# One early load of x, and TensorE products that nothing reads in the last chunks of a two-layer cross-attention kernel

**Profiler page.** The page is one execution under the profiler, slowest core; times in us unless marked ns, Lnnn a source line. Parts: engine busy times, 40 slices in busy tenths (PEclk is TensorE's granted clock), DMA queues, the critical chain, the costliest instruction groups (busy, mean ns, idle before and its releaser), DMA issues.

```text
span 450.9 us, 20290 instructions
## 1 busy us (share of the span) xinstructions
PE 379.4 (84%) x8885; PEld 275.3 (61%) x8885; DVE 294.8 (65%) x738; ACT 262.4 (58%) x459; POOL 139.9 (31%) x207
## 2 busy tenths in 40 slices
PE   3668497999698999899989999999898989685775
PEld 2336365666466676767667676667676677553664
DVE  5436458466956996689577966798389549716232
ACT  2467261765385768556775686477656765453452
POOL 7100245114620552046113621264047106302000
PEclk9957887799999999999999999999999999898568
DMA  6652404422253234332433343233411300131101
GB/s 189 206 169 84 108 30 133 135 63 86 87 151 108 102 81 147 103 119 68 136 98 125 98 119 107 76 113 93 127 47 64 109 1 28 52 92 48 51 3 47
DMA packets 43512, 42.88 MB, mean 95 GB/s; under 512 B 4745, under 2 KB 35929, under 8 KB 43425
## 3 DMA queue, kind: packets, MB, share of 16 engines
q1 hardware_dynamic: 41972, 39.87, 29.3%
q0 software_dynamic: 624, 1.26, 1.1%
q10 hardware_dynamic: 828, 0.46, 0.3%
HBM read 23.65 MB, written 17.83 MB: 92 GB/s over the span
## 4 chain that ended last, share of the span: by engine, by line
PE 49%; DVE 20%; ACT 10%; issue 8%; POOL 7%; DMA 5%; ACTq 1%; SPq 1%; DVEq 0%; POOLq 0%
PE dense L692 12%; PE dense L715 7%; DVE top L1014 6%; PE mixed L878 3%; PE key L848 3%; PE key L839 3%; PE dense L697 3%; PE mixed L886 3%; ACT probs L526 2%; DMA k_stack<-scratch_k 2%; PE side L911 2%; PE query L806 2%; PE query L798 2%; DVE k_part L1004 2%; ACT L526 2%
## 5 line engine op out<-in xcount | busy, mean ns | idle before, releaser
L1014 DVE TENSOR_REDUCE top<-query 128x8 f32<-128x1024 f32 (+1 forms) x96 | 117.1, 1220 | 54.8 <-PE query L806 38.3
L526 ACT ACTIVATE probs<-key 128x1024 f32<-128x1024 f32 x96 | 98.3, 1024 | 78.2 <-PE key L848 53.8
L465 POOL TENSOR_TENSOR top<-top 128x8 bf16<-128x8 f32 (+1 forms) x96 | 20.4, 214 | 170.9 <-DVE top L1014 169.6
L458 POOL TENSOR_TENSOR rstd_x<-var_eps_x,half 128x4 f32<-128x4 f32 x24 | 24.5, 1020 | 96.0 <-DVE var_eps_x L976 96.0
L848 PE MATMUL key<-top_row,spread 48*64 48x128 bf16 x1536 | 49.0, 227 | 4.0 <-ACT top_row L531 3.8
L878 PE MATMUL mixed<-probs,v 128*32 128x128 f32 x1024 | 42.1, 283 | 0.0
L839 PE MATMUL key<-q_stack,k_stack 48*64 48x128 f16 x1024 | 40.3, 221 | 0.0
L547 ACT COPY o_t<-mixed 128x256 f32<-128x256 f32 x96 | 35.4, 368 | 7.9 <-PE mixed L886 5.7
L848 PEld LDWEIGHTS key<-top_row,spread 48*64 48x64 bf16 x1536 | 33.9, 110 | 6.5 <-ACT probs L526 5.4
L692 PE MATMUL dense<-normed_ft,w 128*128 128x512 f32 x64 | 31.7, 619 | 5.2 <-ACT normed_ft L567 5.1
L715 PE MATMUL dense<-w,hidden 128*128 128x128 f32 x256 | 31.9, 279 | 2.8 <-DVE x L1047 2.2
(11 more groups left out here) (120 smaller groups left out, 782.0 us busy)
## 6 DMA issues: line engine op xcount, KB each, us to landing
k_stack<-scratch_k SPq DMA_DIRECT2D x64, 96.0 KB, 2.2
q_stack<-scratch_q SPq DMA_DIRECT2D x64, 96.0 KB
scratch_k<-k_part SPq DMA_DIRECT2D x8, 512.0 KB, 2.8
scratch_k<-k_part SPq DMA_DIRECT2D x16, 256.0 KB, 2.5
scratch_q<-q_part SPq DMA_DIRECT2D x16, 256.0 KB, 2.7
k_stack<-scratch_k SPq DMA_DIRECT2D x64, 48.0 KB
x_in<-in_x SPq DMA_DIRECT2D x8, 256.0 KB, 4.6
scratch_q<-q_part SPq DMA_DIRECT2D x16, 128.0 KB, 2.3
```

The source lines that it names most:

```text
L526: nc.scalar.activation(probs[u.number % 2][:].rearrange("p h q -> p (h q)"), key[:].rearrange("p h x -> p (h x)"), ACT.Exp, scale=SCALE).t ...
L1014: nc.vector.tensor_reduce(maxima, query[:].rearrange("p h x -> p (h x)").rearrange("p (a k) -> p a k", a=w), AX_X, ALU.max, negate=True).t ...
```

**Old kernel.**

| what | before |
|---|---|
| time, median of 3 (lowest to highest) | 455.7 us (455.4 to 456.06) |
| the profiled execution's own time | 452.7 us |
| its span | 450.9 us |
| mean granted TensorE clock, share of full speed | 0.93 |
| PE, DVE, ACT, POOL busy | 84%, 65%, 58%, 31% |
| issue of the x load of chunk 2 (L399) | 47.01 us from the span's start |
| x loads, from issue to landing, median | 4.6 us |
| granted clock in 410:415, 415:420, 420:425 us | 0.70, 0.84, 0.50 |
| granted clock in 425:430, 430:435, 435:440 us | 0.59, 0.75, 0.50 |
| one 64x512 bf16 product (L832), mean | 398 ns |
| an earlier pair of L692, at 384.37 us, where the clock was 1.00 | 1.13 us |

**Computes.**

```python
def _L0(x, context, ...):                    # 16 heads of 8, 64 tokens per batch, 64 batches
    qkv = (_ln(x, g1, be1) @ w_qkv + b_qkv)
    q, k_self, v_self = ...
    k_ctx, v_ctx = (context @ w_ckv + b_ckv)
    k = concatenate([k_self, k_ctx]); v = concatenate([v_self, v_ctx])
    scores = where(mask, einsum('bthd,bshd->bhts', q, k) * scale, -inf)   # own keys causal, context keys free
    x = x + softmax(scores) @ v
    hdn = gelu(_ln(_ln(x, g2, be2), gf, bf) @ w1 + b1)
    return x + (hdn @ w2 + b2)

def _L1(query, key_value, key_mask, ...):    # query: the output of _L0; key_value: the same context
    Q = _layer_norm(query) @ wq.T + bq; K = key_value @ wk.T + bk; V = key_value @ wv.T + bv
    probs = softmax(where(key_mask == 0, -1e9, Q K^T / sqrt(8)))
    return (probs @ V) @ wo.T + bo + query
```

**Change tried.** The load of chunk 2's x moves from step -2 to step -6 of SyncE's list, behind the load of the same chunk's context and ahead of chunk 1's stores and fills; its buffer is the third of three and has held nothing before. A helper `keep_busy(n)` on TensorE makes n bf16 products of 128x512 into the PSUM bank that the next dense job will overwrite. It waits for that bank to have been read, and nothing reads what it writes. It is called with 10 ahead of the wait for the last chunk's second normalized x (step 103), with 6 ahead of the first layer-1 unit's scores by query of the last chunk (step 109), and with 2 in each of the steps 107, 108, 113 and 114, ahead of the scores by key.

```diff
--- before.py
+++ after.py
@@ -384,6 +384,8 @@
                     if c >= 2:
                         sp.wait_ge(s_done["ctx_t"], c - 1)
                         sp.dma_start(ctx_in[c % 2][:], ctx_d[c]).then_inc(s_ctx_in[c % 2], 16)
+                    if c == 2:
+                        sp.dma_start(x_in[c][:], x_d[c]).then_inc(s_x_in[c], 16)
                 for c in due(-18, s, IN):
                     if c > 0:
                         sp.wait_ge(s_fill["k"], FILLS["k"] * c)
@@ -393,9 +395,8 @@
                     sp.wait_ge(s_read["k_ctx"], c + 1)
                     store_low("k", c, K_LOW, flat[:, 1:2], s_read["k0"])
                 for c in due(-26, s, IN):
-                    if c >= 2:
-                        if c >= 3:
-                            sp.wait_ge(s_x1, TILES * (c - 2))
+                    if c >= 3:
+                        sp.wait_ge(s_x1, TILES * (c - 2))
                         sp.dma_start(x_in[c % 3][:], x_d[c]).then_inc(s_x_in[c % 3], 16)
                 for c in due(11, s, L1):
                     at = TILES // 2 if c == LAST else 0
@@ -680,6 +681,15 @@
                     old, old_c = ORDER[len(started) - 3]
                     pe.wait_ge(s_read[old], 1 if old == "out_a" else old_c + 1)
                 return dense_bank[BANK[name, c]]
+
+            def keep_busy(n):
+                old, old_c = ORDER[len(started) - 2]
+                pe.wait_ge(s_read[old], 1 if old == "out_a" else old_c + 1)
+                for _ in range(n):
+                    nc.tensor.matmul(dense_bank[BANK[ORDER[len(started)]]][:], identity_b[:],
+                                     spread[0][:, 0:4].rearrange("p n k -> p (n k)"), start=True, stop=True)
 
             def transposes(name, c, src):
                 b = open_job(name, c)
@@ -767,6 +777,8 @@
                 for c in job_due("k1", s):
                     product("k1", c, w_t[:, 1, :], ctx_t[c % 3])
                 for c in job_due("x2_t", s):
+                    if c == LAST:
+                        keep_busy(10)
                     pe.wait_ge(s_norm["x2"], c + 1)
                     transposes("x2_t", c, normed_2)
                 for c in job_due("v0a", s):
@@ -931,7 +943,11 @@
                     pe.wait_ge(s_spread, 2)
                     pe.wait_ge(s_clear_dve, N_DVE_CLEARS)
                 if s + 3 in UNIT:
+                    if s + 3 == L1[LAST]:
+                        keep_busy(6)
                     by_query(UNIT[s + 3])
+                elif s + 1 in UNIT and s > X2[LAST] + 20:
+                    keep_busy(2)
                 if s + 1 in UNIT:
                     by_key(UNIT[s + 1])
                 dense_first(s)
```

**Effect.** Change in run time: -2.5%.

The changed kernel takes 444.16 us, the median of 4 runs (442.43 to 445.98); the kernel before, timed beside it, takes 455.55 us (454.42 to 456.06). The ratio is 0.9754, with a 95% interval of 0.9709 to 0.9799: 11.4 us less. The profiled execution of after took 443.56 us.

The account below looks back on a forecast made before the run. Where the load moves, a transfer was taken to set the pace. From 455.7 us, 6.0 for the wait, 1.5 for the clock behind it and 0.5 for the tail were subtracted: 447.7 us, range 444.5 to 451.0.

Parts of the forecast that it names:

- The direction: Whole kernel: faster by over 0.2% at 0.93, within 0.2% at 0.03, slower by over 0.2% at 0.04.
- the clock behind the pause: After TensorE's 6.03 us idle: without it 81 products need 3.2 us instead of 5, 1.8 us less, counted as 1.5.
- the gain by the four pairs: Last chunk, in waits such as 0.81 us: cost about nothing, may bring the clock back sooner, perhaps 1.5 us.
- That ten products keep the clock: In TensorE's 3.08 us wait for normalized x: cost nothing, may keep the clock for the pair behind, 1.0 us back.
- that six cost time: At step 109, where TensorE had no wait: cost 1.4 us at full clock to 2.4 us at half.
- The tail: Last chunks with the extra products: the ten, the pairs and the six together sum to about -0.5 us.
- The wait for the transfer: VectorE's 6.38 us wait for chunk 2's x goes; the maxima come about 6.0 us sooner.
- That the earlier start reaches the end of the kernel: Everything behind chunk 2's x hangs on computed data, so the shift was expected to reach the end.
- The way to end slower: Chunk 1's stores delayed, another transfer takes over the wait, 24 products at half clock: 459.5 us; slower by over 0.2%, 0.04.

**Why the prediction was wrong.**

**The main cause.** The early load of chunk 2's x is most of the 11.4 us: alone it made the kernel 9.3 us faster (447.21 us against 456.51). It removed an idle wait of 6.38 us of VectorE for that transfer, and behind it a pause of 6.03 us of TensorE, and with the pause the stretch at 1.2 GHz that had followed. Filling that pause with products that nothing reads, while the load stayed late, made the kernel 3.4 us faster (452.39 us against 455.79, ratio between 0.9896 and 0.9955); so about 6 us of the load's gain are the wait and about 3 the clock. The rest comes from four pairs of extra products in waits of the last chunks: with the early load and these pairs alone the kernel took 444.47 us, and the end of the kernel had 16 us at 1.2 GHz, where with the load alone it had 30.

**What failed.** The forecast was 447.7 us, with 444.5 as its lower end; the time was 444.16 us. The direction held, and so did the wait, the clock behind the pause and the gain by the four pairs. That ten products keep the clock, and that six cost time, did not show. Two terms of the sum were too small.

- *The tail, put at -0.5 us, was worth 2 to 3 us, and this is the largest miss.* The sum had three parts. The ten products in the wait of 3.08 us were to give back 1.0 us by keeping the clock for the pair of products behind: they gave nothing. That pair took 2.07 us with them and 2.08 without, and without the ten the kernel took 444.17 us. The six products, which stand where TensorE had no wait, were to cost 1.4 to 2.4 us. They took 1.46 us, but without them the clock fell a unit earlier: in the traces they cost 0.96 us and gave back 0.90, and without the six the kernel took 444.03 us. No cost can be seen, though the spread of the executions would hide one of up to 2 us. The pairs were to bring 1.5 us and carried everything: from 447.21 us with the load alone to 444.47 with load and pairs, 2.7 us, or 2.0 us when each is taken against the kernel before beside it; with one of the larger groups added it was 3.0 and 3.2 us under the load alone, timed together. In the traces the end of the kernel, from the last chunk's transposes of the normalized x on, took 38.1 us with the load alone, 35.1 with load and pairs, 34.8 with all.
- *The clock behind the pause, put at 1.5 us, was worth about 3.* The forecast priced only 5 us at a clock of 0.50, by counts of products of unlike length, at 1.8 us, and rounded down. The clock was 0.50 from 53.6 to 60.4 us, and TensorE was busy for the last 6.1 us of that, which at full clock would be 3.1 us less. The trace of after gained 2.5 us at one unit, from 6.31 to 8.83 us, and filling the pause alone gave 3.4 us by the medians (2.1 to 4.7 by their interval), 2.6 us by the trace up to that unit.
- *The wait for the transfer, put at 6.0 us, was 6.5.* The maximum behind it started 6.48 us sooner, counted from the unit ahead of it.
- *That the earlier start reaches the end of the kernel* held, but not step by step: the lead was 9.4 us at unit 17, 7.5 at unit 24 and 7.3 at unit 88. The 1.9 us went to a stretch whose clock was 0.79 where the same work had 1.00 before. With the load alone, a program that is the same up to the last chunks, nothing was lost there, and 2 us at another place, behind unit 88: there the clock was 0.50 from 382.4 to 392.6 us, and before only from 391.5 to 394.9 us.
- *Waits read in one execution were subtracted from the median of others.* The profiled execution of before took 452.7 us; 36 timed ones of it lay between 453.7 and 460.2 us. The two traces differ by 9.2 us and the medians by 11.4. The 2 us between them are in no trace. The clock can be a part, since the profiled execution had a mean granted clock of 0.930 and 32 of the timed ones had 0.916 to 0.935, 0.924 on average; where the rest is lost stays open.
- *The way to end slower*, a delay of chunk 1's stores and another transfer taking over the wait, did not come about: the load was issued at 24.36 us, chunk 1's first store at 29.81 us (30.03 before), and TensorE's next weight load waited 0.17 us. Its price of 0.4 us for a product at half clock was a mean of other products at a clock of 0.93, and too low (a pair of extra products took 1.03 us at half clock, 0.62 at full); that changed nothing here.

With the pause filled, the granted clock behind it was 1.00 where it had been 0.50; left empty, the pause lowered the clock after 5.1 us without a product, and it rose again after 6.1 us of work. This agrees with the Trainium skill, TensorE: Matmul & The Clock Gate, section "What's actually happening": the half clock is the default, and activity releases it. Five traces run the same program up to the last chunks with the load early; between units 17 and 24 three of them lost 1.9 us of their lead, one 0.4 us and one nothing. The same section says that the gate keeps a rhythm which the kernel's start does not reset. That fits the difference between these traces, though no run here set that rhythm by itself.

**What to carry to other kernels.**

A load whose buffer is free and whose data need nobody belongs in front of the stores and fills in its queue: look for the one compute instruction that waits on a transfer, then for where that transfer was issued, not for how long it took. Price a pause of TensorE as its length plus what the clock costs behind it, here half as much again. Products that nothing reads paid where they filled short waits in a part of the kernel that had lost its clock (three of about 0.8 us and a shorter one, eight products in all). In one wait of 3.08 us ahead of that part they brought nothing that could be measured; try the small groups alone before adding large ones.

**What had not been expected.**

- Ten products, 2.33 us of work in a wait of 3.08 us, did not keep the clock: it fell some 3 us after them, with waits of 0.82 and 1.07 us in between. With two products in each of two waits of 0.8 us, the stretch at 1.2 GHz around them lasted 3.4 us (414.3 to 417.7 us, early load and pairs), and with the early load alone 23.9 us (413.1 to 437.0 us). It is not so each time: with the 24 products and the late load the stretch that held the first pair lasted 10.2 us (410.8 to 421.0 us).
- Six extra products of 1.46 us on the path, with no wait to lie in, cost nothing that could be seen in the end: 444.03 us without them, 444.16 with them.
- The kernel before varies by 6.5 us between executions (453.7 to 460.2 us), and the one that was profiled was faster than all that were timed.
